# Projections of the next batch at the head of the turn, PSUM banks from a ring of three in order of use, an own tile for the sum with the bias

## The edit

The order of the work of a turn is changed on all five engines. On PE the four projections of the next batch come first, between the scores, and the transposes that they need are made at the end of the turn before; the experts' matmuls are each moved forward by about one place, the transposes of q and k lie behind an expert's matmul each, and the ranks come behind them. DVE, ACT and POOL follow: DVE makes two projections' evictions at the head, the rotation ahead of the sum of the gates, and the first two features of the next batch at the end; POOL takes the reciprocal root ahead of the mask of tile 2 and the two sums of x and xn to the end. Banks are given by a ring that is filled in the order in which the program takes them: three banks and one fixed order of 27 uses in a turn, as before, but another order. The sum of the experts with the bias goes into a tile of its own, `ysum`, in the place of the accumulator `acc[0]`, and the next batch's first accumulation waits for that sum alone instead of the normalised result. The store of a batch is issued one batch later. The functions' `turn` parameters give way to `ring.take` and `ring.at`; only `pe_expert` is shown of these.

```diff
@@ -204,9 +200,10 @@
             for o in two:
                 squared.load_x(Batch(i, o + 2))
                 squared.load_xn(Batch(i, o + 2))
+                if i or o:
+                    squared.store(Batch(i, o - 1))
                 squared.load_y1(Batch(i, o + 2))
-                squared.store(Batch(i, o))
-        for o in two:
+        for o in (-1, 0, 1):
             squared.store(Batch(LASTB, o))
         squared.all_stored()
@@ -944,6 +943,34 @@
+class Ring:
+    def __init__(self, banks, passed, released):
+        self.passed, self.released, self.order = passed, released, {}
+        self.free = [(bank, None) for bank in banks]
+    def grow(self, bank):
+        self.free.insert(0, (bank, None))
+    def take(self, pe, name, b):
+        assert (name, b.number) not in self.order
+        bank, prior = self.free.pop(0)
+        if prior:
+            signal, n = self.released[prior[0]]
+            pe.wait_ge(signal.sem, signal.by(Batch(0, prior[1]), n))
+        self.order[name, b.number] = (len(self.order) + 1, bank)
+        self.free.append((bank, (name, b.number)))
+        return bank
+    def at(self, eng, name, b):
+        full, bank = self.order[name, b.number]
+        eng.wait_ge(self.passed, full)
+        return bank
...
+    ysum = sb("ysum", [P, TT, D])
...
-    TURNS = ["fq1a", "fq1b", "xT'", "wT", "y0a", "qkv'0", "qkv'1", "y0b", "fq2a", "fq2b", "qkv'2", "y1a", "qkv'3", "y1T'",
-             "fq3a", "fq3b", "lg'", "y1b", "y2a", "y2b", "rank'", "q'", "y3a", "k'", "y3b", "bias", "out"]
...
+    released = {"xT": (s["xT"], 1), "q": (s["qT"], 1), "k": (s["kT"], 1), "y1T": (s["y1T"], 1), "lg": (s["lg"], 1),
+                "rank": (s["carry"], 1), "wT": (s["wT"], 1), "bias": (s["ym"], 1), "out": (s["zo"], 1)}
+    released.update({f"qkv{c}": (s["qkv"], c + 1) for c in range(TT)})
+    released.update({f"fq{c}{h}": (s["fqT"], 2 * c - 1 + (h == "b")) for c in range(1, TT) for h in "ab"})
+    released.update({f"y{c}{h}": (s["acc"], E * c + E // 2 * (1 + (h == "b"))) for c in range(TT) for h in "ab"})
+    ring = Ring(G_BANKS, passed, released)
...
-    def pe_expert(b, c, half, turn):
-        pe.wait_ge(turn.prior.sem, turn.moved)
-        to = turn.to
+    def pe_expert(b, c, half):
+        to = ring.take(pe, f"y{c}" + "ab"[half], b)
         nc.tensor.matmul(to[:], y1T[b.parity][:, c * P:(c + 1) * P], mexp[:, half * 512:(half + 1) * 512], start=True, stop=True)\
             .then_inc(passed, 1)
...
-    def pe_body(b, names, begun=False):
-        def T(name):
-            return Turn(b, names, name)
-        n, more = b.next(), names is TURNS
+    def pe_body(b, begun=False):
+        n, more = b.next(), b.number + 1 < NB
         if not begun:
             pe_scores(b, 0, 0)
+        if more:
+            pe_qkv(n, 0)
+            pe_qkv(n, 1)
+        if not begun:
             pe_scores(b, 0, 1)
-        pe_fq(b, 1, (T("fq1a"), T("fq1b")))
+        pe_expert(b, 0, 0)
+        pe_fq(b, 1)
         if not begun:
             pe_state(b, 0)
         if more:
-            pe_xT(n, T("xT'"))
-        pe_wT(b, T("wT"))
+            pe_qkv(n, 2)
         if not begun:
             pe_scores(b, 1, 0)
-        pe_expert(b, 0, 0, T("y0a"))
+        pe_expert(b, 0, 1)
         pe_values(b, 0)
         if more:
-            pe_qkv(n, 0, T("qkv'0"))
-            pe_qkv(n, 1, T("qkv'1"))
+            pe_qkv(n, 3)
         pe_scores(b, 1, 1)
-        pe_expert(b, 0, 1, T("y0b"))
-        pe_fq(b, 2, (T("fq2a"), T("fq2b")))
+        pe_expert(b, 1, 0)
+        pe_fq(b, 2)
         pe_state(b, 1)
+        pe_wT(b)
+        pe_expert(b, 1, 1)
         pe_scores(b, 2, 0)
-        if more:
-            pe_qkv(n, 2, T("qkv'2"))
-        pe_expert(b, 1, 0, T("y1a"))
         pe_values(b, 1)
         if more:
-            pe_qkv(n, 3, T("qkv'3"))
-            pe_y1T(n, T("y1T'"))
-        pe_fq(b, 3, (T("fq3a"), T("fq3b")))
-        if more:
-            pe_logits(n, T("lg'"))
+            pe_y1T(n)
+        pe_expert(b, 2, 0)
         pe_scores(b, 2, 1)
-        pe_expert(b, 1, 1, T("y1b"))
+        pe_fq(b, 3)
+        pe_expert(b, 2, 1)
+        if more:
+            pe_logits(n)
         pe_state(b, 2)
         pe_scores(b, 3, 0)
-        pe_expert(b, 2, 0, T("y2a"))
         pe_values(b, 2)
-        pe_expert(b, 2, 1, T("y2b"))
+        pe_expert(b, 3, 0)
+        if more:
+            pe_turn_qk(n, 0)
         pe_scores(b, 3, 1)
         if more:
-            pe_rank(n, T("rank'"))
-            pe_turn_qk(n, 0, T("q'"))
-        pe_expert(b, 3, 0, T("y3a"))
-        if more:
-            pe_turn_qk(n, 1, T("k'"))
-        pe_expert(b, 3, 1, T("y3b"))
+            pe_turn_qk(n, 1)
+            pe_rank(n)
+        pe_expert(b, 3, 1)
+        if b.number + 2 < NB:
+            pe_xT(n.next())
         pe_values(b, 3)
-        pe_bias(b, T("bias"))
-        pe_out(b, T("out"))
...
-    def act_body(b, names, begun=False):
-        def T(name):
-            return Turn(b, names, name)
-        n, more = b.next(), names is TURNS
+    def act_body(b, begun=False):
+        n, more = b.next(), b.number + 1 < NB
         if not begun:
             act_square(b, 0, 0)
             act_square(b, 0, 1)
-        act_fqT(b, 1, (T("fq1a"), T("fq1b")))
-        if more:
-            act_xT(n, T("xT'"))
-        act_wT(b, T("wT"))
+        act_fqT(b, 1)
         if not begun:
             act_square(b, 1, 0)
         act_zT(b, 0)
         act_square(b, 1, 1)
-        act_fqT(b, 2, (T("fq2a"), T("fq2b")))
+        if more:
+            act_square_qk(n)
+        act_fqT(b, 2)
+        act_wT(b)
         act_square(b, 2, 0)
+        if more:
+            act_rsqrt(n)
         act_zT(b, 1)
         if more:
-            act_y1T(n, T("y1T'"))
-            act_square_qk(n)
-        act_fqT(b, 3, (T("fq3a"), T("fq3b")))
-        if more:
-            act_rsqrt(n)
+            act_y1T(n)
         act_square(b, 2, 1)
-        if more:
+        act_fqT(b, 3)
+        if more:
+            act_vm(n, 0)
+            act_vm(n, 2)
             act_gate(n)
         act_square(b, 3, 0)
-        if more:
-            act_vm(n, 0)
-            act_vm(n, 2)
         act_zT(b, 2)
+        if more:
+            act_double(n)
+            act_qT(n)
         act_square(b, 3, 1)
         if more:
-            act_double(n)
-            act_qT(n, T("q'"))
-            act_kT(n, T("k'"))
+            act_kT(n)
+        if b.number + 2 < NB:
+            act_xT(n.next())
         act_zT(b, 3)
@@ -1500,19 +1479,21 @@
             pool_mask(b, 0, 1, zero)
         if before:
             pool_rstd2(p)
-            pool_gain(p)
         pool_mask(b, 1, 0, zero)
         pool_mask(b, 1, 1, zero)
+        if before:
+            pool_gain(p)
+        if more:
+            pool_newton(n)
         pool_mask(b, 2, 0, zero)
+        if more:
+            pool_cos(n)
+        pool_mask(b, 2, 1, zero)
+        pool_mask(b, 3, 0, zero)
+        pool_mask(b, 3, 1, zero)
         if more:
             pool_xxn(n)
             pool_res(n)
-            pool_newton(n)
-        pool_mask(b, 2, 1, zero)
-        if more:
-            pool_cos(n)
-        pool_mask(b, 3, 0, zero)
-        pool_mask(b, 3, 1, zero)
...
-                dve.wait_ge(s["z2"].sem, s["z2"].by(b.prev()))
+                dve.wait_ge(s["ym"].sem, s["ym"].by(b.prev()))
...
-    def dve_ym(b, turn):
-        dve.wait_ge(passed, turn.full)
-        src = turn.to
+    def dve_ym(b):
+        src = ring.at(dve, "bias", b)
         dve.wait_ge(s["acc"].sem, s["acc"].by(b))
-        nc.vector.tensor_tensor(acc[0][:], acc[1][:], src[:].rearrange("p (c d) -> p c d", c=TT), ALU.add).then_inc(s["ym"].sem, 1)
+        dve.wait_ge(s["z2"].sem, s["z2"].by(b.prev()))
+        nc.vector.tensor_tensor(ysum[:], acc[1][:], src[:].rearrange("p (c d) -> p c d", c=TT), ALU.add).then_inc(s["ym"].sem, 1)
...
-    def dve_body(b, names, before=True, more=True, begun=False):
-        def T(name):
-            return Turn(b, names, name)
+    def dve_body(b, before=True, more=True, begun=False):
         n, p = b.next(), b.prev()
         if before:
-            dve_ym(p, Turn(p, TURNS, "bias"))
-            dve_residual(p, Turn(p, TURNS, "out"))
-        if not begun:
-            dve_fq(b, 1)
-            dve_fk(b, 0)
+            dve_ym(p)
+            dve_residual(p)
+        if more:
+            dve_qkv(n, 0)
+            dve_qkv(n, 1)
         if before:
             dve_stats2(p)
         if not begun:
             dve_fk(b, 1)
+        dve_expert(b, 0, 0)
+        if more:
+            dve_qkv(n, 2)
+        dve_state(b, 0)
         dve_fq(b, 2)
-        dve_state(b, 0)
+        dve_expert(b, 0, 1)
+        if more:
+            dve_qkv(n, 3)
         if before:
             dve_norm2(p)
-        dve_expert(b, 0, 0, T("y0a"))
+        dve_expert(b, 1, 0)
+        dve_state(b, 1)
+        dve_fk(b, 2)
+        if more:
+            dve_ms(n)
+        dve_expert(b, 1, 1)
         if before:
```

(173 more changed lines are left out.)

70 lines of the change are left out of this document (27 added, 43 removed).

## The computation

```python
xn = layernorm(x)
# layer A: 16 heads of width 8, causal, squared scores
q, k, v = split(xn @ Wq.T + bq), split(xn @ Wk.T + bk), split(xn @ Wv.T + bv)
q = rope(rmsnorm(q, norm_w)); k = rope(rmsnorm(k, norm_w))
pattern = square(einsum('bqhd,bkhd->bhqk', q, k) / 8) * causal
a = xn + einsum('bhqk,bkhd->bqhd', pattern, v).reshape(B, S, 128) @ Wo.T
# layer B: softmax attention and norm, then a mixture of 8 experts (a limited number of tokens each)
y1 = ln(xn + mha(xn), ln1_g, ln1_b)
gates = softmax(y1 @ wg); idx = argmax(gates)
# rank of a token among those of its expert decides whether it is kept
out = where(keep, gate_val * ((y1 @ w1[idx] + b1[idx]) @ w2[idx] + b2[idx]), 0)
f = ln(y1 + out, ln2_g, ln2_b)
return x + a + f
```

## Where the time went without the edit

| | |
|---|---|
| median of 3 runs | 918.56 us (918.22 to 921.7) |
| the profiled execution's own time | 919.14 us |
| its span in the profile | 917.3 us |
| granted TensorE clock, mean over the span | 0.931 |
| busy, share of the span: PE, DVE, POOL, ACT | 87%, 77%, 55%, 47% |
| chain of work that ended last: PE, POOL, issue, DVE, ACT | 59%, 13%, 9%, 9%, 8% |

### Its profile

The page is one execution under the profiler, slowest core; times in us unless marked ns, Lnnn a source line. Parts: engine busy times, 40 slices in busy tenths (PEclk is TensorE's granted clock), DMA queues, the critical chain, the costliest instruction groups (busy, mean ns, idle before and its releaser), DMA issues.

```text
span 917.3 us, 22134 instructions
## 1 busy us (share of the span) xinstructions
PE 793.7 (87%) x8130; PEld 499.2 (54%) x8130; DVE 707.5 (77%) x1817; ACT 433.9 (47%) x929; POOL 502.2 (55%) x666
## 2 busy tenths in 40 slices
PE   3787888794989898989989998989898989889895
PEld 1655665572555565545555555555555545555553
DVE  1488888876597877788888888787877788888785
ACT  3388888833344343434443434444443444443441
POOL 4146667555356564647464655556564546473642
PEclk9799999995899997999999999999997999999998
DMA  9212223212001010101101010101010101000000
GB/s 271 70 50 80 70 74 93 75 51 69 1 14 36 13 37 13 36 13 36 28 21 48 9 40 13 35 13 36 13 37 12 36 13 36 22 26 25 2 14 12
DMA packets 42203, 36.49 MB, mean 40 GB/s; under 512 B 1744, under 2 KB 34544, under 8 KB 42096
## 3 DMA queue, kind: packets, MB, share of 16 engines
q1 hardware_dynamic: 40320, 29.37, 11.4%
q10 hardware_dynamic: 1776, 5.70, 2.0%
HBM read 22.48 MB, written 12.58 MB: 38 GB/s over the span
## 4 chain that ended last, share of the span: by engine, by line
PE 59%; POOL 13%; issue 9%; DVE 9%; ACT 8%; DMA 0%; POOLq 0%; DVEq 0%; ACTq 0%
PE bank L1236 11%; PE bank L1139 10%; POOL t L1468 6%; PE bank L1113 6%; PE bank L1184 5%; PE bank L1164 4%; PE bank L1178 4%; POOL pat L1444 3%; PE bank L1151 2%; DVE acc L1663 2%; DVE ms L1547 2%; PE bank L1194 2%; PE bank L1244 2%; ACT kTm L708 2%; DVE pT L869 2%
## 5 line engine op out<-in xcount | busy, mean ns | idle before, releaser
L1444 POOL TENSOR_SCALAR_AFFINE_SELECT pat<-pat 128x512 f32<-128x512 f32 x256 | 219.7, 884 | 233.6 <-ACT pat L1358 228.1
L1358 ACT ACTIVATE pat<-bank 128x512 f32<-128x512 f32 x256 | 138.9, 593 | 176.0 <-PE bank L1139 173.5
L1663 DVE SCALAR_TENSOR_TENSOR acc<-bank,w,acc 128x128 f32<-128x128 f32 x448 | 156.9, 350 | 27.8 <-PE bank L1236 14.1
L1236 PE MATMUL bank<-mexp,y1T 128*128 128x512 f32 x256 | 158.4, 704 | 8.3 <-DVE acc L1663 8.3
L1139 PE MATMUL bank<-qm,b_kT 32*32 32x512 f32 (+3 forms) x2048 | 145.4, 447 | 13.7 <-ACT pat L1358 12.0
L1236 PEld LDWEIGHTS bank<-mexp,y1T 128*128 128x128 f32 x256 | 43.3, 206 | 73.9 <-issue 42.7
L1376 ACT ACTIVATE zT<-bank 128x128 f32<-128x128 f32 x64 | 17.8, 278 | 131.4 <-PE bank L1184 131.4
L1178 PEld LDWEIGHTS bank<-fqT,state 128*128 128x128 f32 x480 | 64.4, 199 | 28.0 <-issue 27.9
L1184 PE MATMUL bank<-pat,vm 128*32 128x128 f32 x2048 | 70.0, 278 | 0.0
L1164 PEld LDWEIGHTS bank<-qkv,fk 128*128 128x128 f32 x480 | 61.6, 200 | 7.7 <-issue 7.7
L1164 PE MATMUL bank<-qkv,fk 128*128 128x128 f32 x480 | 64.3, 283 | 0.0
(11 more groups left out here) (147 smaller groups left out, 1513.5 us busy)
## 6 DMA issues: line engine op xcount, KB each, us to landing
xs<-x_dram SPq DMA_DIRECT2D x16, 256.0 KB
xn_scratch<-xn SPq DMA_DIRECT2D x16, 256.0 KB
y_scratch<-y SPq DMA_DIRECT2D x16, 256.0 KB
b_xs<-x_dram SPq DMA_DIRECT2D x16, 256.0 KB, 3.3
b_xn<-xn_scratch SPq DMA_DIRECT2D x16, 256.0 KB, 3.6
b_y<-y_scratch SPq DMA_DIRECT2D x16, 256.0 KB, 2.8
out_dram<-outs SPq DMA_DIRECT2D x16, 256.0 KB, 2.5
w1T<-w1T_dram ACTq DMA_DIRECT2D x4, 512.0 KB, 11.7
```

The source lines that it names most:

```text
L1236: nc.tensor.matmul(to[:], y1T[b.parity][:, c * P:(c + 1) * P], mexp[:, half * 512:(half + 1) * 512], start=True, stop=True)\
L1358: nc.scalar.activation(pat[c % 2][:, g * GA:(g + 1) * GA, :].rearrange("p j q -> p (j q)"), S_BANKS[k][:], ACT.Square, scale=1.0 / DA).the ...
L1444: nc.gpsimd.affine_select(out=heads, in_=heads, compare_op=ALU.is_ge, fill=zero, base=0, pattern=[[0, GA], [1, P]], channel_multiplier=-1) ...
L1663: nc.vector.scalar_tensor_tensor(out=acc[e % 2][:, c, :], in0=src[:, k * D:(k + 1) * D], scalar=w[b.parity][:, c, e:e + 1], in1=prior, op0 ...
```

## Forecast, written ahead of the run

The prediction took TensorE, with holes, to bound the second stage. Turns of 40 to 41 us instead of 43.98 would save 3.6 us in 15 turns, 54 us: 918.6 - 54 = 864 us, with 838 to 893 us for 8 in 10.

## Measured

Change in run time: +5.4%.

The changed kernel takes 971.02 us (median of 4 runs, 966.52 to 985.94) against 918.89 us before: ratio 1.0545, 95% interval 1.0475 to 1.0615. It is slower.

What follows compares the result with a forecast made beforehand.

Steps and rivals of the forecast that it cites:

- TensorE bounds the second stage, with holes: Second stage: a turn of 43.98 us, less 2.85 us of holes and 3 us of low clock, would be about 38 us.
- a turn of 40 to 41 us: Second stage: the turn length expected after the change, against 43.98 us before, since not all holes would go.
- the 54 us forecast: Second stage: the total saving expected, 3.6 us in each of 15 turns with a next batch.
- The hole of 1.75 us in front of the transposes of q and k: TensorE's wait for the rotated q and k should go, since projections come about a third of a turn earlier.
- the 0.80 us between the first scores: TensorE's wait for the square between the first two scores; two projections would lie there instead.
- VectorE's waits come back as TensorE waits of one or two us: Waits for projections at the head and the third behind the first expert return, some with low clock; three banks.
- The low clock goes with the q and k hole: Behind the 1.75 us hole TensorE ran at a lower clock, an estimated 3 us per turn; this should go too.
- The way to the other side: VectorE waits at several places, TensorE stalls twice, clock falls after each: 45 us turn, 934 us; slower by over 0.5%: 0.06.

## Review

### Why the prediction was wrong

The change makes the kernel 52 us slower (971.02 against 918.89 us). The main cause is a new hole of 2.17 us in TensorE's work, in front of the second half of the experts of the third tile in every turn, and the low clock that follows it. In the new order on TensorE the feature transposes, which take two of the three shared banks, lie between the two halves, so the second half needs the bank of the first. VectorE reads that bank only after the normalising product of q and k, which waits for GpSimd. With VectorE reading that bank first, and nothing else changed, the kernel took 893.55 us; with the hole merely filled by needless matmuls, the wait unchanged, it took 915.72 us.

- *TensorE bounds the second stage, with holes, and at full clock without holes a turn would take about 38 us.* Right as far as the runs show: the turn of 47.89 us less 3.62 us of holes and 6.8 us of clock is 37.5 us, and with the new hole removed the usual turn took 40.27 us, 1.8 us of it in smaller waits. But the turn of 43.98 us from which the saving was counted is a long one: the 14 turns before took 43.2 us on average. At that base a turn of 40 to 41 us saves about 12 us less than the 54 us forecast.
- *The hole of 1.75 us in front of the transposes of q and k goes, as does the 0.80 us between the first scores.* Right: in the turn after, TensorE waits at neither place.
- *VectorE's waits come back as TensorE waits of one or two us, behind three banks.* Right in kind, and the sum was 3.62 us, where a turn of 40 to 41 us allowed 2 to 3 us for waits and clock together. The waits at the head, which were named, are small (0.46 us); the large one lies at the third tile. VectorE is no later there than before (it takes up the first half 3.3 us after its matmul begins, 3.6 us before the change), and the product of q and k lay ahead of these sums before, too. What is new is whose bank the second half takes: before it was that of the logits, and nothing waited. The prediction counted three banks but did not follow which use takes the bank of which.
- *The low clock goes with the q and k hole, and only some of the new waits have a low clock behind them: two or three us per turn for waits and clock together.* This is the term that failed. The clock fell to half behind the new hole in every turn, for longer than behind the old one: 1.7 to 6.8 us were lost there, 4.9 us on average, where it had been 1.7 us in most turns. The mean clock of the second stage is 0.87 instead of 0.95, which is 6.1 us of a turn instead of 2.2. Turns at full clock are 41.0 us long in both kernels, so the clock is the whole loss.
- *The way to the other side was TensorE standing twice where it stood once, the clock falling after each, and a turn of 45 us: 934 us.* That was the mechanism in the main, with its price too low (47.2 us on average in the profiled execution) and a chance of only 0.06: it took one large hole, with a longer low stretch behind it. The profile before held the warning: it showed the clock falling behind one hole of 1.75 us in each turn.

With the new hole gone the kernel is still 30 us above the 864 us forecast, and its gain of 25 us over the kernel before is mostly clock: the profiled span is 23 us shorter, and the span times the missing share of the clock fell by some 19 us (63 to 45 us). At full clock the new order saved about 5 us, by this estimate, since other waits came in the place of the old ones.

Taking away the hole at the end of a turn (0.97 us), by reading the last experts' bank before the ranks, gave 963.1 us, so that hole alone is not the cause. It has its part: behind six of these holes the clock fell, too, and cost 20 us of the profiled execution together; but with them gone the loss behind the large hole rose to 5.1 or 6.8 us in every turn. Both holes were not taken away together. Why the low clock lasts longer than before is half settled: with 1.8 us of needless matmuls put between the late matmul and the logits, the hole stayed at 2.18 us, the loss behind it was 1.7 us in every turn in place of 1.7 to 6.8, and the kernel took 944.83 us. So the work behind the hole matters, though not alone, since in the changed kernel the loss differs from turn to turn with the same work behind the hole. Which property of it matters stays open. The order of the banks by itself, the tile for the sum with the bias and the later store were not run alone; with all three kept and the order of two steps on VectorE changed, the kernel is 25 us faster than before.

The Trainium skill, in "Perfetto Trace Analysis", section "Optimization Strategy", says that the same gap repeating on the engine that should be saturated can mean too little memory for the next tile. The gap here is of that form, 2.17 us of waiting for one of three banks in every turn; but no bank was added to remove it, an order was changed. In "TensorE: Matmul & The Clock Gate", section "A second HAM failure mode: psum-queue depth-cycling", it describes a kernel that cycles through PSUM banks in each iteration, with short idle times between groups of matmuls so frequent that the clock swings between its two levels. This trace agrees in the swing: 1.00 ahead of the 2.17 us, 0.50 behind it.

### What to carry to other kernels

When an order is changed for an engine that works in program order, write down which use takes the bank of which, and follow each bank to its reader: what lies in the reader's order ahead of the read, and what does that wait for? A late read that nobody waited for becomes a hole when the banks come round in another order. Price a hole in TensorE's work with the clock behind it, in every repeat; here 2.17 us of standing cost 1.7 to 6.8 us more, 4.9 us on average. The order of two neighbouring steps on VectorE was worth 77 us of 971.

### What was not expected of the hardware

More work made the kernel faster twice: 1.78 us of needless matmuls in the hole took 971.02 to 915.72 us, and the same work behind the hole took it to 944.83 us. With 1.63 us of standing left in one piece the clock stayed at 1.00 behind 11 of 13 holes, where it fell behind each of 14 holes of 2.17 us, and behind six of the holes of 0.97 to 0.99 us in the same run; at 1.63 us two runs of the same kernel took 904.53 and 930.39 us.
